# Deformable-convolution block on 8 cores: products folded on GpSimd, weights built on VectorE

## Chip, cores and metric

One Trainium2 chip, 8 cores, one image of the batch on each, with no exchange between them. The metric is the device time in microseconds (us) of the slowest core. Engines: TensorE (PE), VectorE (DVE), ScalarE (ACT), GpSimd (POOL) and SyncE (SP), each with its own instruction stream, tied together by semaphores.

## What is computed

A MetaFormer block on x of 8 x 64 x 16 x 16, float32:

```python
x = x + deformable_conv(_ln_c(x))        # 3x3 taps, 8 channel groups of 8, bilinear sampling
t = _to_tokens(x)
t = t + moe_ffn(_ln_t(t))                # 16 experts, the best 2 of each token
x = _from_tokens(t, x)

# in the deformable convolution, G = 8 groups, KK = 9 taps:
off  = conv2d(x, w_off, b_off)           # where each tap of each group samples
attn = softmax(conv2d(x, w_attn, b_attn), over the taps)
samp = bilinear_sample(x, base + off)
out  = einsum('bgnkhw,bgkhw,ognk->bohw', samp, attn, w_out) + b_out
```

## The kernel before

The 256 tokens of a core are two tiles of 128 tokens, one token a partition. A *unit* is one tap of one tile (18 units: 0 to 8 are tile 0, 9 to 17 tile 1), a *group* is two units (9 groups). Unit 8 and unit 9, so both tiles, share group 4.

Sampling is made of matrix products. The image is cut into five overlapping windows of 4 rows. For each token, tap and channel group there is a weight over 4 x 16 places of a window (row weight times column weight), and the same weights are multiplied with all five windows; a mask then picks the window that the sample lies in. A group passes through these steps:

1. `build(n)` (`build_weights`, L259): `wgt` = row weights `wrow` x column weights `hcol`, 128 x 1024 floats, one `tensor_tensor` with both inputs in SBUF. In the kernel before VectorE builds groups 1, 3, 4 and half of group 0, GpSimd half of group 0 and groups 2, 5, 6, 7, 8.
2. `transposes(u)` (L816): TensorE transposes the weights of a unit in four pieces into a PSUM bank.
3. `evacuate(u)` (L680): ScalarE copies the bank to `wgt_t`, 128 x 512. With three buffers it waits for the products of unit u - 3.
4. `window_products(n)` (L831): 32 matmuls for two units, into one of two pairs of PSUM banks; for n of 2 and more it waits for `pick(n - 2)`.
5. `pick(n)` (L484): VectorE multiplies the products (PSUM) with `mask` into `prod`, 128 x 640: 16 (unit, channel group) x 8 channels x 5 windows.
6. `fold(n)` (L491): VectorE sums the five windows with one `tensor_reduce` into `samp`, 128 x 128. `prod` has two buffers.

GpSimd also computes the column distances (L326), the masks with `pick_mask(j)` (L340), `rstd2` with `token_deviation(j)` (L348) and `gexp` with `gate_exp(j)` (L354). Mask 0 serves units 0 to 8, mask 1 units 9 to 17; so pick(4) is the first that needs mask 1.

When five folds are done, tile 0 goes on while tile 1 is still sampled: `tail_transposes(0)` (L846, L849; TensorE), `tail(0)` (L685, L687; ScalarE), `tail_conv(0)` (L859; the output convolution), on VectorE `residual_norm` (L500 to L514: `x1`, statistics, `y_tok`, with `rstd2` from GpSimd between), `y_transpose` (L865), `y_first` (L693) and `gate_logits` (L871). Then `route` (L524 to L558) finds the two experts and their shares, and `hidden(q)` (L890), `gate_hidden` (L733), VectorE's `hidden` (L596), `expert_out` (L904) and `add_experts` (L615) run in eight quads of experts, four for each tile. `tail_transposes(1)`, which needs all nine folds, stands behind hidden(1) in TensorE's order, and `expert_out(0)` and `tail_conv(1)` behind it.

Each engine works strictly in the order in which its instructions are written; the loops at the end of each engine's function set that order, and all waits are written out by hand. SP and ACT issue all DMAs. PSUM is eight banks: 0 and 1 for the tail, 2 and 3 for transposes, 4 to 7 for the products, then reused by the experts.

Of the kernel before, what the change touches and what calls it, by code (L numbers as in the profile page):

```python
# [19 lines left out]
ALU = mybir.AluOpType  # L20
ACT = mybir.ActivationFunctionType
AX = mybir.AxisListType

CORES = 8
P = 128
B, C, H, W = 8, 64, 16, 16
G, CG, KK = 8, 8, 9
# [5 lines left out]
WINS = -(-(H - 1) // STEP)  # L33
# [4 lines left out]
GROUPS = UNITS // 2  # L38
# [9 lines left out]

WARM = (17, 4)
WGT_BUFS = 4  # L50


COL_PARTS = (((0, 2 * G), (2 * G, 4 * G), (4 * G, SAMPLES)), ((0, 3 * G), (3 * G, 6 * G), (6 * G, SAMPLES)))
# [29 lines left out]
def block_kernel(nc, x_tokens, w_pos, w_xl, positions, small, w_out, gate, gate_bias, w1, w2, w3, out):  # L83
    with ExitStack() as ctx:
        def sb(name, shape, dt=F32):
            return ctx.enter_context(nc.sbuf_tensor(name, shape, dt))

        def sem(name):
            return ctx.enter_context(nc.semaphore(name))
# [52 lines left out]

        wgt = [sb(f"wgt{i}", [P, 2 * G, ROWS, W]) for i in range(WGT_BUFS)]
        wgt_t = [sb(f"wgt_t{i}", [P, PAIRS, P]) for i in range(3)]
        prod = [sb(f"prod{i}", [P, 2 * G, CG, WINS]) for i in range(2)]
        samp = sb("samp", [P, UNITS, G, CG])
        samp_t = sb("samp_t", [P, TILES, OSTEPS, P])

# [82 lines left out]
        s_mm = sem("s_mm")  # L231
        s_pick = sem("s_pick")
        s_samp = sem("s_samp")
        s_st = sem("s_st")
        s_se = sem("s_se")
        s_out = sem("s_out")
# [36 lines left out]
        def group_units(n):  # L273
            return (2 * n, 2 * n + 1)
# [18 lines left out]
        def _(pool):  # L293
# [36 lines left out]
            def build(n, units):  # L330
                wait_build(pool, n, units)
                follow(P, s_wgt[n] if n else s_wgt_second, 1)
                build_weights(nc.gpsimd, n, units).then_inc(s_wgt[n] if n else s_wgt_second, 1)

            def pick_mask(j):
# [6 lines left out]
                    chosen[:, j].rearrange("p (k g) v -> p k g v", g=G),  # L342
                    arec[:, j].unsqueeze(1).unsqueeze(3).broadcast_to([P, KK, G, WINS]), ALU.mult).then_inc(s_mask, 1)

            def token_deviation(j):
                pool.wait_ge(s_norm2[j], NORM2["eps"])
                follow(P, s_rstd2, j + 1)
                nc.gpsimd.tensor_tensor(rstd2[:, j:j + 1], var_eps2[:, j:j + 1], minus_half[:, 0:1],  # L348
                                        ALU.pow).then_inc(s_rstd2, 1)

            def gate_exp(j):
                pool.wait_ge(s_route[j], ROUTE["gdif"])
                follow(P, s_gexp, j + 1)
                nc.gpsimd.tensor_tensor(gexp[:, j], euler[:], gdif[:, j], ALU.pow).then_inc(s_gexp, 1)  # L354
# [8 lines left out]
            col_distances(1, 1)  # L363
            col_distances(1, 2)
            pick_mask(1)
            build(5, group_units(5))
            build(6, group_units(6))
            build(7, group_units(7))
            build(8, group_units(8))
            token_deviation(0)  # L370
            gate_exp(0)
            token_deviation(1)
            gate_exp(1)

        @block.vector
        def _(dve):
# [95 lines left out]
            def build(n, units):  # L472
                wait_build(dve, n, units)
                build_weights(nc.vector, n, units).then_inc(s_wgt[n], 1)

            def pick(n):

                dve.wait_ge(s_mm, 2 * n + 2)
                dve.wait_ge(s_mask, (2 * n + 1) // KK + 1)
                if n >= 2:  # L480
                    dve.wait_ge(s_samp, n - 1)
                bank = MM_BANK + 2 * (n % 2)
                slots = banks[:, bank:bank + 2, :].rearrange("p u (g x) -> p (u g) x", x=SLOT)
                nc.vector.tensor_tensor(  # L484
                    prod[n % 2][:], slots[:, :, 0:CW].rearrange("p s (c v) -> p s c v", v=WINS),
                    mask[:, 2 * G * n:2 * G * (n + 1), :].unsqueeze(2).broadcast_to([P, 2 * G, CG, WINS]),
                    ALU.mult).then_inc(s_pick, 1)

            def fold(n):
                dve.wait_ge(s_pick, n + 1)  # L490
                nc.vector.tensor_reduce(samp[:, 2 * n:2 * n + 2].rearrange("p u g c -> p (u g c)"),  # L491
                                        prod[n % 2][:].rearrange("p s c v -> p (s c) v"), AX.X,
                                        ALU.add).then_inc(s_samp, 1)

            def residual_norm(j, step):

# [72 lines left out]
            row_weights(1)  # L569
            front_sums(1)  # L570

            for n in range(1, GROUPS):
                if n == 6:
                    residual_norm(0, "y")
                if n == 8:
                    for step in route_steps[:ROUTE["gdif"]]:
                        route(0, step)
                pick(n)
                if n not in (5, 6):
                    fold(n - 1)  # L580
                if n in (4, 5):

                    fold(n)
                if n == 5:
                    for step in ("x1", "stats", "moments", "eps"):
                        residual_norm(0, step)
                if n == 1:
                    build(4, group_units(4))
            fold(GROUPS - 1)

            def hidden(q):

# [46 lines left out]
        def _(act):  # L639
# [72 lines left out]
            for n in range(GROUPS):  # L712
                if n + 1 < GROUPS:
                    evacuate(2 * n + 2)
                    if n == 0:
                        row_weights(1)
                        exponentials(1)
                    evacuate(2 * n + 3)
                if n < 3:
                    col_weights(1, n)  # L720
                if n == 3:

                    nc.scalar.activation(silu_warm[:], cst[:, 0:1], ACT.Silu)
                if n == 5:
                    tail(0)
                if n == 6:
                    y_first(0)

            def gate_hidden(q):
# [13 lines left out]
        def _(pe):  # L743
# [108 lines left out]
            def tail_conv(j):  # L852
                pe.wait_ge(s_se, 2 * j + 2)
                pe.wait_ge(s_wo, 16)
                pe.wait_ge(s_ones, 1)
                for s in range(OSTEPS):
                    k = P if s < OSTEPS - 1 else C + 1
                    for half in HALVES:
                        last = nc.tensor.matmul(banks[half, OUT_BANK, OUT_COLS], samp_t[0:k, j, s, half], wo[0:k, s, :],  # L859
                                                start=(s == 0), stop=(s == OSTEPS - 1))  # L860
                last.then_inc(s_out, 1)
# [6 lines left out]
            def gate_logits(j):  # L868
                pe.wait_ge(s_ych, j + 1)
                pe.wait_ge(s_gate_in, 32)  # L870
                nc.tensor.matmul(banks[:, OUT_BANK, GATE_COLS], y_ch[0:C, j], gw[:], start=True,  # L871
                                 stop=True).then_inc(s_gate, 1)
# [39 lines left out]
            for n in range(GROUPS):  # L912
                if n + 1 < GROUPS:
                    transposes(2 * n + 2)
                    transposes(2 * n + 3)
                if n == 6:
                    tail_conv(0)
                if n == 7:
                    y_transpose(0)
                window_products(n)  # L920
                if n == 5:
                    tail_transposes(0)
                if n == 7:
                    gate_logits(0)
            for q in range(TILES * QUADS):
                hidden(q)
                if q == 1:
# [66 lines left out]
```

## Time and profile before

| | |
|---|---|
| median of 3 runs | 68.67 us (68.64 to 69.27) |
| profiled execution | 69.04 us |
| its span, first to last instruction of the slowest core (core 1) | 66.5 us |
| spans of all cores | 63.6 to 66.5 us |
| busy on core 1: PE, DVE, ACT, POOL | 50.9, 51.8, 28.3, 25.6 us |

The profile is of one execution. A row of a timeline gives start and duration in us, then engine, line and operation, the tile written and the tiles read, the shape, and how many instructions are merged in the row; in brackets stands how long the engine had been idle and which instruction released it. Durations of pipelined neighbours overlap a little, so from one start to the next start is often less than a duration. The granted clock is that of TensorE, as a share of 2.4 GHz.

### The profile page before, as it was taken

The page shows a single profiled execution, that of the slowest core. Times are in us where ns is not written, and L with a number is a line of the kernel's source. Part 1 is how long each engine was busy: PE and PEld are TensorE (multiplying, and loading weights), DVE is VectorE, ACT ScalarE, POOL GpSimd, SP SyncE. Part 2 cuts the span into 40 slices and gives each one's busy share as a digit, 9 for nine tenths or more (in the row PEclk, how much of TensorE's full clock was granted, in tenths as well). Part 3 has the DMA queues.
Part 4 walks back from the last instruction along what each step waited for, and adds up shares of the span by engine and source line. Part 5 has one row for each costly group of instructions (what it writes and reads, how often), then busy time and mean ns, then how long its engine had stood idle before and what let it go on. Part 6 is the DMA issues. An engine that isn't in the chain of part 4 may idle for free.

```text
span 66.5 us, 2016 instructions; the slowest of 8 cores (63.6 to 66.5 us)
## 1 busy us (share of the span) xinstructions
PE 50.9 (76%) x799; PEld 43.5 (65%) x799; DVE 51.8 (78%) x143; ACT 28.3 (43%) x61; POOL 25.6 (38%) x33
## 2 busy tenths in 40 slices
PE   3989096079979990499999999995894899759510
PEld 2756095069678980489888898994683899648400
DVE  4846829999999999930879646699995869999780
ACT  0703008991299887036973734306403133330200
POOL 5183007778969889999800020030003003000000
PEclk9999999975799999856999999999999999999996
DMA  0789899920000000000000000000000000000000
GB/s 0 164 45 298 181 237 191 277 58 0 0 0 0 0 15 0 0 0 0 0 10 0 5 0 0 10 0 0 0 10 0 0 0 0 10 20 0 0 0 20
DMA packets 1552, 2.57 MB, mean 39 GB/s; under 512 B 772, under 2 KB 1160, under 8 KB 1416
## 3 DMA queue, kind: packets, MB, share of 16 engines
q1 hardware_dynamic: 1392, 2.43, 17.1%
q8 instruction: 6, 0.10, 0.7%
q10 hardware_dynamic: 152, 0.02, 0.3%
q14 instruction: 2, 0.02, 0.1%
HBM read 2.39 MB, written 0.07 MB: 37 GB/s over the span
## 4 chain that ended last, share of the span: by engine, by line
DVE 47%; PE 26%; issue 10%; DMA 10%; ACT 2%; SPq 1%; POOL 1%; DVEq 0%
DMA wxl<-in_w_xl 10%; PE banks L831 9%; PE banks L816 7%; DVE samp L491 7%; DVE wgt L259 7%; DVE acc L615 6%; DVE prod L484 5%; DVE hid L596 4%; PE banks L890 3%; DVE hrow L427 3%; DVE wrow L457 3%; PE banks L774 2%; ACT silu L733 2%; PE banks L859 1%; PE banks L904 1%
## 5 line engine op out<-in xcount | busy, mean ns | idle before, releaser
L816 PE MATMUL banks<-ident,wgt 128*128 128x128 f32 x72 | 10.9, 296 | 5.3 <-DVE wgt L259 5.0
L680 ACT ACTIVATE wgt_t<-banks 128x512 f32<-128x512 f32 x18 | 10.6, 594 | 9.5 <-PE banks L816 5.3
L831 PE MATMUL banks<-win,wgt_t 128*64 128x80 f32 x288 | 12.9, 247 | 0.0
L816 PEld LDWEIGHTS banks<-ident,wgt 128*128 128x128 f32 x72 | 8.4, 150 | 6.7 <-DVE wgt L259 5.3
L831 PEld LDWEIGHTS banks<-win,wgt_t 128*64 128x64 f32 x288 | 11.5, 147 | 1.3 <-issue 0.8
L259 POOL TENSOR_TENSOR wgt<-wrow,hcol 128x1024 f32<-128x1024 f32 (+1 forms) x6 | 12.0, 2028 | 0.4 <-DVE wrow L457 0.4
L484 DVE TENSOR_TENSOR prod<-banks,mask 128x640 f32<-128x640 f32 x9 | 7.3, 814 | 4.3 <-PE banks L831 4.3
L733 ACT ACTIVATE silu<-banks 128x512 f32<-128x512 f32 x8 | 4.8, 597 | 11.5 <-PE banks L890 11.5
L890 PE MATMUL banks<-y_ch,w12s 64*128 64x128 f32 x128 | 9.0, 283 | 0.0
L890 PEld LDWEIGHTS banks<-y_ch,w12s 64*128 64x128 f32 x128 | 7.7, 187 | 0.6
L326 POOL TENSOR_TENSOR hcol<-px,cst 128x384 f32<-128x384 f32 (+2 forms) x5 | 5.9, 1193 | 5.5 <-DVE amax L437 4.9
L491 DVE TENSOR_REDUCE samp<-prod 128x128 f32<-128x640 f32 x9 | 7.1, 808 | 0.0
L904 PE MATMUL banks<-w3s,hid 128*64 128x64 f32 x128 | 5.5, 228 | 1.9 <-DVE hid L596 1.9
L904 PEld LDWEIGHTS banks<-w3s,hid 128*64 128x64 f32 x128 | 4.4, 137 | 3.0 <-DVE hid L596 2.6
L596 DVE TENSOR_TENSOR hid<-silu,banks 128x512 f32<-128x512 f32 x8 | 5.4, 680 | 1.2 <-ACT silu L733 1.2
L259 DVE TENSOR_TENSOR wgt<-wrow,hcol 128x1024 f32<-128x1024 f32 (+1 forms) x4 | 6.1, 1525 | 0.0
L615 DVE SCALAR_TENSOR_TENSOR acc<-banks,disp,acc 128x64 f32<-128x64 f32 x28 | 6.0, 274 | 0.0
L348 POOL TENSOR_TENSOR rstd<-var_eps,minus_half 128x1 f32<-128x1 f32 x2 | 1.1, 550 | 12.5 <-DVE var_eps L510 12.5
L665 ACT ACTIVATE hcol<-hcol 128x384 f32<-128x384 f32 (+2 forms) x6 | 3.1, 517 | 4.3 <-DVE hcol L434 4.3
L747 PE MATMUL banks<-warm 128*128 128x256 bf16 x21 | 4.0, 366 | 1.1 <-DVE warm L377 1.1
L354 POOL TENSOR_TENSOR gexp<-euler,gdif 128x1 f32<-128x1 f32 x2 | 1.1, 548 | 8.7 <-DVE gdif L533 8.7
L747 PEld LDWEIGHTS banks<-warm 128*128 128x128 bf16 x21 | 2.7, 135 | 1.9 <-DVE warm L377 1.1
(98 smaller groups left out, 64.7 us busy)
## 6 DMA issues: line engine op xcount, KB each, us to landing
w12s<-in_w SPq DMA_DIRECT2D x2, 512.0 KB, 9.4
w3s<-in_w SPq DMA_DIRECT2D x1, 512.0 KB, 9.5
wxl<-in_w_xl SPq DMA_DIRECT2D x1, 360.0 KB, 6.6
wp<-in_w_pos SPq DMA_DIRECT2D x1, 180.0 KB, 4.5
wo<-in_w_out SPq DMA_DIRECT2D x1, 160.0 KB, 10.1
x_tok<-in_x SPq DMA_DIRECT2D x1, 64.0 KB, 1.9
out_tokens<-result SPq DMA_DIRECT2D x2, 32.0 KB, 1.5
cst<-in_small ACTq DMA_DIRECT2D x1, 20.0 KB, 4.5
```

Of the source, the lines that this page charges most:

```text
L259: return eng.tensor_tensor(wgt[n % WGT_BUFS][:, lo:hi], wrow[:, s, :].unsqueeze(3).broadcast_to(shape), hcol[:, s, :].unsqueeze(2).broadca ...
L484: nc.vector.tensor_tensor(prod[n % 2][:], slots[:, :, 0:CW].rearrange("p s (c v) -> p s c v", v=WINS), mask[:, 2 * G * n:2 * G * (n + 1), ...
L491: nc.vector.tensor_reduce(samp[:, 2 * n:2 * n + 2].rearrange("p u g c -> p (u g c)"), prod[n % 2][:].rearrange("p s c v -> p (s c) v"), AX ...
L596: nc.vector.tensor_tensor(hid[q % 2][:], silu[q % 2][:], banks[:, H2_BANK + q % 2, :], ALU.mult).then_inc(s_hid, 1)
L615: nc.vector.scalar_tensor_tensor(acc[:, j, e % 2], src, disp[:, j, e:e + 1], x1[:, j] if e == 0 else acc[:, j, e % 2], ALU.mult, ALU.add). ...
L680: nc.scalar.activation(wgt_t[u % 3][:], banks[:, TR_BANK + u % 2, :] .rearrange("p (a t) -> p a t", a=PAIRS), ACT.Copy).then_inc(s_ev, 1)
L733: nc.scalar.activation(silu[q % 2][:], banks[:, H1_BANK + q % 2, :], ACT.Silu).then_inc(s_silu, 1)
L747: nc.tensor.matmul(banks[:, MM_BANK, 0:2 * P], warm[:, 0:P], warm[:, 0:2 * P], start=True, stop=True)
L816: last = nc.tensor.transpose(banks[:, TR_BANK + u % 2, P * a:P * (a + 1)], wgt[n % WGT_BUFS][:, g:g + 2].rearrange("p g r w -> p (g r w)") ...
L831: last = nc.tensor.matmul(slots[half, :, 0:CW], wgt_t[u % 3][:, a, half], win[:, a], start=True, stop=True)
L890: last = nc.tensor.matmul(banks[:, bank + q % 2, P * i:P * (i + 1)], w12[rows, e, :], y_ch[rows, j], start=True, stop=True)
L904: last = nc.tensor.matmul(banks[half, EO_BANK + q % 2, C * i:C * (i + 1)], hid[q % 2][:, tokens], w3s[:, QUAD * (q % QUADS) + i, :], start ...
```

## The change

GpSimd no longer builds groups 5 to 8; VectorE does, four groups ahead of the pick, and group 4 ahead of pick(1). VectorE no longer folds; GpSimd does, with three dependent additions: windows 0, 1 plus windows 2, 3 (256 results a partition), the two halves (128), and window 4 (128). `prod` has three buffers instead of two. The tail of tile 0 moves later in the orders of TensorE, ScalarE and VectorE, `gate_logits(0)` behind the last products, and the first routing steps behind the last pick. On GpSimd, token_deviation(0) stands behind fold(5), gate_exp(0) behind fold(7) and ahead of fold(8).

```diff
--- before.py
+++ after.py
@@ -48,6 +48,7 @@
 
 WARM = (17, 4)
 WGT_BUFS = 4
+PROD_BUFS = 3
 
 
 COL_PARTS = (((0, 2 * G), (2 * G, 4 * G), (4 * G, SAMPLES)), ((0, 3 * G), (3 * G, 6 * G), (6 * G, SAMPLES)))
@@ -142,7 +143,9 @@
 
         wgt = [sb(f"wgt{i}", [P, 2 * G, ROWS, W]) for i in range(WGT_BUFS)]
         wgt_t = [sb(f"wgt_t{i}", [P, PAIRS, P]) for i in range(3)]
-        prod = [sb(f"prod{i}", [P, 2 * G, CG, WINS]) for i in range(2)]
+        prod = [sb(f"prod{i}", [P, 2 * G, CG, WINS]) for i in range(PROD_BUFS)]
+        half_sum = sb("half_sum", [P, 2 * G * CG, 2])
+        near_sum = sb("near_sum", [P, 2 * G * CG])
         samp = sb("samp", [P, UNITS, G, CG])
         samp_t = sb("samp_t", [P, TILES, OSTEPS, P])
 
@@ -231,6 +234,7 @@
         s_mm = sem("s_mm")
         s_pick = sem("s_pick")
         s_samp = sem("s_samp")
+        s_halves = sem("s_halves")
         s_st = sem("s_st")
         s_se = sem("s_se")
         s_out = sem("s_out")
@@ -342,6 +346,18 @@
                     chosen[:, j].rearrange("p (k g) v -> p k g v", g=G),
                     arec[:, j].unsqueeze(1).unsqueeze(3).broadcast_to([P, KK, G, WINS]), ALU.mult).then_inc(s_mask, 1)
 
+            def fold(n):
+
+                pool.wait_ge(s_pick, n + 1)
+                values = prod[n % PROD_BUFS][:].rearrange("p s c v -> p (s c) v")
+                pool.wait_ge(s_halves, 2 * n)
+                nc.gpsimd.tensor_tensor(half_sum[:], values[:, :, 0:2], values[:, :, 2:4], ALU.add).then_inc(s_halves, 1)
+                pool.wait_ge(s_halves, 2 * n + 1)
+                nc.gpsimd.tensor_tensor(near_sum[:], half_sum[:, :, 0], half_sum[:, :, 1], ALU.add).then_inc(s_halves, 1)
+                pool.wait_ge(s_halves, 2 * n + 2)
+                nc.gpsimd.tensor_tensor(samp[:, 2 * n:2 * n + 2].rearrange("p u g c -> p (u g c)"), near_sum[:],
+                                        values[:, :, 4], ALU.add).then_inc(s_samp, 1)
+
             def token_deviation(j):
                 pool.wait_ge(s_norm2[j], NORM2["eps"])
                 follow(P, s_rstd2, j + 1)
@@ -363,12 +379,13 @@
             col_distances(1, 1)
             col_distances(1, 2)
             pick_mask(1)
-            build(5, group_units(5))
-            build(6, group_units(6))
-            build(7, group_units(7))
-            build(8, group_units(8))
+            for n in range(6):
+                fold(n)
             token_deviation(0)
+            fold(6)
+            fold(7)
             gate_exp(0)
+            fold(8)
             token_deviation(1)
             gate_exp(1)
 
@@ -477,20 +494,14 @@
 
                 dve.wait_ge(s_mm, 2 * n + 2)
                 dve.wait_ge(s_mask, (2 * n + 1) // KK + 1)
-                if n >= 2:
-                    dve.wait_ge(s_samp, n - 1)
+                if n >= PROD_BUFS:
+                    dve.wait_ge(s_samp, n - PROD_BUFS + 1)
                 bank = MM_BANK + 2 * (n % 2)
                 slots = banks[:, bank:bank + 2, :].rearrange("p u (g x) -> p (u g) x", x=SLOT)
                 nc.vector.tensor_tensor(
-                    prod[n % 2][:], slots[:, :, 0:CW].rearrange("p s (c v) -> p s c v", v=WINS),
+                    prod[n % PROD_BUFS][:], slots[:, :, 0:CW].rearrange("p s (c v) -> p s c v", v=WINS),
                     mask[:, 2 * G * n:2 * G * (n + 1), :].unsqueeze(2).broadcast_to([P, 2 * G, CG, WINS]),
                     ALU.mult).then_inc(s_pick, 1)
-
-            def fold(n):
-                dve.wait_ge(s_pick, n + 1)
-                nc.vector.tensor_reduce(samp[:, 2 * n:2 * n + 2].rearrange("p u g c -> p (u g c)"),
-                                        prod[n % 2][:].rearrange("p s c v -> p (s c) v"), AX.X,
-                                        ALU.add).then_inc(s_samp, 1)
 
             def residual_norm(j, step):
 
@@ -569,24 +580,18 @@
             row_weights(1)
             front_sums(1)
 
+            build(4, group_units(4))
             for n in range(1, GROUPS):
+                pick(n)
+                if n == 6:
+                    for step in ("x1", "stats", "moments", "eps"):
+                        residual_norm(0, step)
+                if n + 4 < GROUPS:
+                    build(n + 4, group_units(n + 4))
                 if n == 6:
                     residual_norm(0, "y")
-                if n == 8:
-                    for step in route_steps[:ROUTE["gdif"]]:
-                        route(0, step)
-                pick(n)
-                if n not in (5, 6):
-                    fold(n - 1)
-                if n in (4, 5):
-
-                    fold(n)
-                if n == 5:
-                    for step in ("x1", "stats", "moments", "eps"):
-                        residual_norm(0, step)
-                if n == 1:
-                    build(4, group_units(4))
-            fold(GROUPS - 1)
+            for step in route_steps[:ROUTE["gdif"]]:
+                route(0, step)
 
             def hidden(q):
 
@@ -721,9 +726,9 @@
                 if n == 3:
 
                     nc.scalar.activation(silu_warm[:], cst[:, 0:1], ACT.Silu)
-                if n == 5:
+                if n == 6:
                     tail(0)
-                if n == 6:
+                if n == 7:
                     y_first(0)
 
             def gate_hidden(q):
@@ -914,14 +919,13 @@
                     transposes(2 * n + 2)
                     transposes(2 * n + 3)
                 if n == 6:
+                    tail_transposes(0)
+                window_products(n)
+                if n == 6:
                     tail_conv(0)
                 if n == 7:
                     y_transpose(0)
-                window_products(n)
-                if n == 5:
-                    tail_transposes(0)
-                if n == 7:
-                    gate_logits(0)
+            gate_logits(0)
             for q in range(TILES * QUADS):
                 hidden(q)
                 if q == 1:
```

## Rows read from the trace of the kernel before

**Rows 1.** The chain that ended last, from the page: shares by engine

```profile
DVE 47%; PE 26%; issue 10%; DMA 10%; ACT 2%; SPq 1%; POOL 1%; DVEq 0%
```

**Rows 2.** Timeline of TensorE on core 1: start us, us, what, count

```profile
23.77 1.33 PE L831 MATMUL banks<-win,wgt_t 128*64 128x80 f32 x32
27.45 1.68 PE L816 MATMUL banks<-ident,wgt 128*128 128x128 f32 x8 [2.35 <-DVE wgt L259]
29.05 2.35 PE L831 MATMUL banks<-win,wgt_t 128*64 128x80 f32 x32
...
36.06 0.66 PE L846 MATMUL banks<-ident,samp 128*128 128x128 f32 x4
36.55 0.27 PE L849 MATMUL banks<-ident,samp 128*64 128x128 f32 x1
...
37.67 0.80 PE L859 MATMUL banks<-wo,samp_t 128*64 128x64 f32 x20
...
43.57 2.06 PE L890 MATMUL banks<-y_ch,w12s 64*128 64x128 f32 x32
46.43 0.66 PE L846 MATMUL banks<-ident,samp 128*128 128x128 f32 x4 [0.80 <-DVE samp L491]
...
48.04 0.80 PE L859 MATMUL banks<-wo,samp_t 128*64 128x64 f32 x20 [0.23 <-ACT samp_t L687]
```

**Rows 3.** Timeline of VectorE on core 1, the stretch of the first groups

```profile
14.97 1.17 DVE L259 TENSOR_TENSOR wgt<-wrow,hcol 128x1024 f32<-128x1024 f32 x1
...
23.38 0.77 DVE L484 TENSOR_TENSOR prod<-banks,mask 128x640 f32<-128x640 f32 x1
24.07 0.80 DVE L491 TENSOR_REDUCE samp<-prod 128x128 f32<-128x640 f32 x1
24.80 2.59 DVE L259 TENSOR_TENSOR wgt<-wrow,hcol 128x1024 f32<-128x1024 f32 x1
```

**Rows 4.** Timeline of GpSimd on core 1, operations with two inputs

```profile
11.25 1.34 POOL L326 TENSOR_TENSOR hcol<-px,cst 128x640 f32<-128x640 f32 x1
...
23.61 0.82 POOL L340 TENSOR_TENSOR mask<-chosen,arec 128x360 f32<-128x360 f32 x1 [0.65 <-DVE arec L470]
24.39 1.92 POOL L259 TENSOR_TENSOR wgt<-wrow,hcol 128x1024 f32<-128x1024 f32 x1
26.27 2.91 POOL L259 TENSOR_TENSOR wgt<-wrow,hcol 128x1024 f32<-128x1024 f32 x1
```

**Rows 5.** Stretches of core 1: us, busy of each engine, granted clock, DMA

```profile
27.40:31.40 4.00, 3.95 (x41) 3.51 (x42) 1.45 (x2) 1.48 (x3) 4.00 (x3) 0.57 0.00 0
```

**Rows 6.** Timeline of TensorE on core 2, the same groups

```profile
26.66 1.09 PE L816 MATMUL banks<-ident,wgt 128*128 128x128 f32 x8 [2.53 <-DVE wgt L259]
27.69 1.33 PE L831 MATMUL banks<-win,wgt_t 128*64 128x80 f32 x32
```

**Rows 7.** Timeline of VectorE on core 1, normalization, routing, tile 1

```profile
38.52 0.22 DVE L500 TENSOR_TENSOR x<-banks,x_tok 128x64 f32<-128x64 f32 x1 [0.83 <-PE banks L859]
38.77 0.23 DVE L504 BATCH_NORM_STATS2 stats<-x 128x6 f32<-128x64 f32 x1
...
40.08 0.35 DVE L514 TENSOR_SCALAR y_tok<-x,moments,rstd 128x128 f32<-128x128 f32 x1 [0.67 <-POOL rstd L348]
...
43.58 0.16 DVE L524 TENSOR_TENSOR logit<-banks,gb 128x16 f32<-128x16 f32 x1
...
49.78 0.22 DVE L500 TENSOR_TENSOR x<-banks,x_tok 128x64 f32<-128x64 f32 x1
```

**Rows 8.** Timeline of GpSimd on core 1, a select and a power

```profile
1.18 0.29 POOL L298 TENSOR_SCALAR_AFFINE_SELECT ident<-ident 128x128 f32<-128x128 f32 x1 [0.17 <-POOL euler L296]
...
44.22 0.55 POOL L354 TENSOR_TENSOR gexp<-euler,gdif 128x1 f32<-128x1 f32 x1 [4.18 <-DVE gdif L533]
```

**Rows 9.** Timeline of ScalarE on core 1, the tail of tile 0

```profile
36.86 0.60 ACT L685 ACTIVATE samp_t<-banks 128x512 f32<-128x512 f32 x1 [0.44 <-PE banks L849]
37.36 0.26 ACT L687 ACTIVATE samp_t<-banks 64x128 f32<-64x128 f32 x1
```

## The prediction

> **What bounds the kernel now.** I read the chain of waits first: VectorE holds 47% of it and TensorE 26% [rows 1], so in the group loop I looked at which of the two waits for the other. TensorE's timeline shows one large hole: the transposes of group 4 start at 27.45 us after a wait of 2.35 us for a weight build, although the products before them began at 23.77 and take 1.28 (1.33 with the overlapped end), that is to 25.05 [rows 2]. VectorE's timeline says why: build(4) stands behind pick(1) and fold(0), starts at 24.80 and takes 2.59 us, where build(1) took 1.17 [rows 3]. GpSimd's timeline gives the rest [rows 4]: its own build ran from 24.39 to 26.31; VectorE's build ended 1.08 us after that, at 27.39, which is one undisturbed build; and GpSimd's next build, issued at 26.27, took 2.91 us, because it stood until 27.39 and then took its usual 1.8. So a build on VectorE and an operation of GpSimd that reads the same memory run one after the other, whoever came first. I call this taking turns. A pick does not take part: at 23.38 beside GpSimd's mask it took 0.77, and the mask its 0.82.
>
> The hole has a second price. After it the granted clock of core 1 is 0.57 for 27.4 to 31.4 [rows 5], near the lower level of 1.2 GHz; eight transposes take 1.68 us and the products 2.35 [rows 2]. Core 2 had the same hole (2.53) and stayed at 2.4 GHz, with 1.09 and 1.33 [rows 6]. So a stall of 2.5 us drops the clock on some cores only. On core 1 hole and drop cost 2.35 + 0.59 + 1.02, about 4 us.
>
> **What the change removes and adds.** VectorE loses nine folds, some 0.74 each from start to next start [rows 3], and gains builds 5 to 8. GpSimd loses these four builds and gains nine folds of three additions, of 256, 128 and 128 results a partition, each waiting for the one before. Build(4) moves ahead of pick(1): issued at 23.38, where pick(1) stands now, it ends at 24.47, before TensorE needs it at 25.05. The hole goes. A third product buffer lets pick(n) wait for fold(n-3). GpSimd and SP issue no new DMAs, and none is moved.
>
> *An addition on GpSimd.* No row shows one this small. Undisturbed rows with two inputs are 360 results in 0.82, 640 in 1.34 and 1024 in 1.92 us [rows 4]. The outer two give 1.66 ns a result and 0.22 us fixed: 0.65 for 256, 0.44 for 128. The slope from 360 to 640 gives 0.63 and 0.39, that from 640 to 1024 gives 0.76 and 0.57; these are the bounds. The handover between dependent additions lies between 0.03 (a dependent pair on VectorE, 38.74 to 38.77 [rows 7]) and 0.17 (GpSimd's idle time before its first select [rows 8]); I take 0.10. A fold alone is 0.65 + 0.44 + 0.44 + 2 x 0.10 = 1.73 us, the value in the middle of a smooth line through all sizes; bounds 1.47 and 2.24.
>
> In the third addition one input is every fifth float, 20 bytes apart, and no row shows GpSimd reading so. The Trainium skill (GPSIMD Engine Reference, Performance pitfalls for Q7 kernels) puts a step above 8 bytes at about 2.9 cycles an element instead of 1.9; by it an estimate for 128 results is 0.1 us more a fold, and the sum would end about 0.6 us higher.
>
> *The group loop on core 1, worked.* Mask(1), ready at 23.61 and 0.82 long, waits its turn behind build(4) and ends at 25.27. Pick(1) runs 24.47 to 25.21. From here I set picks of 0.74, builds of 1.09 (start to next start) and the additions in order, with turns between builds and additions:
> build(5) 25.27 to 26.36; first addition of fold(0) to 27.01; pick(2) to 27.10; build(6) to 28.19; rest of fold(0) to 29.17; pick(3), which waits for fold(0), to 29.95; two additions of fold(1) to 30.36; build(7) to 31.45; end of fold(1) 31.89; pick(4) to 32.67; two additions of fold(2) to 33.08; build(8) to 34.17; end of fold(2) 34.61, of fold(3) 36.34, of fold(4) 38.07.
> TensorE needs 2.3 us a group (1.03 and 1.28, rows 2 and 6) and has its weights and picks in time: from 25.05 it is through transposes(14, 15) near 33.0. There tail_transposes(0) waits for five folds, until F = 38.1, and everything of TensorE is queued behind it. In place of the hole of 2.35 us comes one of 5.1.
>
> *The tail of tile 0.* After so long a wait I expect all cores to drop, as some did after 2.5. tail_transposes(0) takes 0.76 at full clock (36.06 to 36.82 [rows 2]), the products 1.28; with the ratios of the drop now (1.68/1.09 and 2.35/1.33, about 1.65 for the first) 1.27 and 2.28. Half of products(6) are done at F + 2.5. Then, new, ScalarE's evacuate(15), which waits for that half, stands ahead of tail(0): 0.6, and 0.76 [rows 9] with 0.1 overlapped; tail_conv(0) 0.80 with its handovers. It ends at E = F + 4.65 = 42.75 (F + 3.64 at full clock). In the old order transposes(14, 15) covered this stall of TensorE; that cover is gone, and it costs 0.8 at full clock. Behind E, x1 to y_tok takes 1.9 (38.52 to 40.43 [rows 7]) and lies under 2.3 of transposes(16, 17) and products(7); fold(5) is over by then, so token_deviation(0) is not late. y_transpose 0.25, products(8) 1.26, gate_logits 0.32: E + 4.1. Pick(8) holds VectorE to E + 4.6, logit to gdif takes 0.5 (from 43.58 [rows 7], gexp starting at 44.22 [rows 8]): E + 5.1. gate_exp(0) ends at E + 5.72 (0.55, and fold(7) was over at E + 4.8). Only behind it comes fold(8), so tail_transposes(1) start at S = E + 5.81 + 1.73 = 50.3, while TensorE has been through hidden(0) and hidden(1) (2.06) since E + 6.2. Now S is 46.43 [rows 2].
>
> *What comes back.* Now x1 of tile 1 starts at 49.78 [rows 7], 3.35 us after S, because VectorE still folds at S and then routes ahead of hid(1). After the change routing runs while fold(8) does, and x1 waits only for tail_conv(1), whose end lies at S + 2.41 (48.04 + 0.80 [rows 2]). That gives back 0.94 us. Behind x1 the order is the old one.
>
> **Sum.** x1 comes at 50.3 + 2.4 = 52.7 instead of 49.78, + 2.9 us. In general it moves by E + f - 41.6, where f is the time of one fold. The profiled execution took 69.04 (span 66.5 and 2.5 around it): 71.9. The median of the three runs is 0.37 below that, so 71.6.
>
> **Rivals.** All as times against the median.
> *Faster: short additions slip in beside the builds and take no turns.* Folds then run from 24.4 without pause, the fifth ends at 24.4 + 5 x 1.73 = 33.05, when TensorE arrives; no drop, E = 36.7, x1 at 46.6, 3.2 earlier: 65.5. It decides at F + f = 37.9 (clock kept): with f = 1.73 the fifth fold must end before 36.2. For it: an addition is a third as long as a build. Against it: builds on the two engines took turns to within 0.1 us. Chance 0.14.
> *About even: folds of 1.47 us, clock kept.* The same table with 0.63, 0.39 and 0.03 gives F = 36.8, E = 40.5, + 0.4: 69.1. For it: core 2 kept its clock after 2.5 us. Against it: this wait would be 3.9. Chance 0.12.
> *Fold as computed, clock kept:* E = 41.75, + 1.9: 70.6. Chance 0.13.
> *Long folds,* 0.76, 0.57, 0.57 and 0.17: F = 40.4, E = 45.05, + 5.7; and fold(7) then ends at E + 6.0, 0.9 behind gdif, which makes up to 75.3. For it: rows of two floats, and of one float, are short for a first and a third addition. Against it: the three rows lie within 0.06 us of one line. Chance 0.18.
> *The forecast,* folds near 1.73 with turns and a drop, 70.9 to 73.0: chance 0.43.
>
> **Numbers.** Faster by over 1% is the first rival, 0.14; within 1% (about what a measurement of this kernel can tell from no change) the second, 0.12; slower the other three, 0.74. The range is 68.4 to 74.5: below it lies the faster rival, above it 0.06 of the long folds. The forecast's own range is 70.9 to 73.0.
>
> **What would show it.** Right: transposes of group 4 without a wait; builds 5 to 8 on VectorE well over 1.17 where a fold runs; a TensorE wait of about 5 us ahead of tail_transposes(0), ended by GpSimd's samp; a granted clock well below 1 after it; a second, shorter wait ahead of tail_transposes(1). Wrong: builds at 1.1 to 1.2 beside running additions, folds below 1.4 us, or no long wait ahead of tail_transposes(0).

## The result and the profile after

The changed kernel takes 71.87 us (median of four runs, 71.51 to 72.04) beside 68.97 for the kernel before: ratio 1.0405, 95% interval 1.0315 to 1.0496. Forecast were 71.6 us and + 2.9 us; + 2.9 us was measured. Times here and below are medians of all executions, while the ratios leave out those that a lower clock of some cores made longer, so a quotient of two medians can differ a little from the ratio. The profiled execution took 72.04 us, its slowest core is now core 7.

Parts 1, 2 and 4 of the page after (core 7; busy us and share of each engine, the granted clock in tenths over 40 slices, and the shares of the chain by engine):

```profile
span 70.2 us, 2043 instructions; the slowest of 8 cores (67.8 to 70.2 us)
PE 54.2 (77%) x799; PEld 45.5 (65%) x799; DVE 49.8 (71%) x138; ACT 28.2 (40%) x61; POOL 35.2 (50%) x56
PEclk9999999755589999999995555999999999999999
PE 29%; POOL 25%; DVE 20%; DMA 9%; issue 8%; ACT 4%; SPq 1%; POOLq 0%; DVEq 0%; ACTq 0%
```

In the chain of waits of the slowest core GpSimd went from 1% [rows 1] to 25%, VectorE from 47% to 20%.

The steps were worked for core 1, so its rows answer. Its build(4) starts 0.22 us later than in the profile of before (23.60 against pick(1)'s 23.38 [rows 3]); I take that off wherever the two are compared. TensorE on core 1:

```profile
25.25 1.10 PE L821 MATMUL banks<-ident,wgt 128*128 128x128 f32 x8
...
32.20 1.30 PE L821 MATMUL banks<-ident,wgt 128*128 128x128 f32 x8
37.53 0.66 PE L851 MATMUL banks<-ident,samp 128*128 128x128 f32 x4 [4.03 <-POOL samp L358]
...
38.23 2.35 PE L836 MATMUL banks<-win,wgt_t 128*64 128x80 f32 x32
40.91 1.16 PE L864 MATMUL banks<-wo,samp_t 128*64 128x64 f32 x20 [0.33 <-ACT samp_t L692]
...
49.70 0.66 PE L851 MATMUL banks<-ident,samp 128*128 128x128 f32 x4 [1.53 <-POOL samp L358]
```

The hole ahead of group 4 [rows 2] is gone: 25.25 has no wait. In its place stand 4.03 us of waiting for the fifth fold, then products at the low clock (2.35 instead of 1.33), and a second wait of 1.53 us for fold(8). The granted clock behind the first wait is 0.62 on core 1 (start and end of the stretch, its length, busy time of PE, PEld, DVE, ACT and POOL, then the clock and the DMA):

```profile
37.53:42.00 4.47, 4.13 (x58) 3.63 (x58) 0.82 (x1) 1.24 (x3) 1.47 (x3) 0.62 0.00 0
```

GpSimd and VectorE on core 1 say why TensorE waits:

```profile
25.41 1.73 POOL L354 TENSOR_TENSOR half_sum<-prod 128x256 f32<-128x256 f32 x1
27.21 0.40 POOL L356 TENSOR_TENSOR near_sum<-half_sum 128x128 f32<-128x128 f32 x1
27.70 1.38 POOL L358 TENSOR_TENSOR samp<-near_sum,prod 128x128 f32<-128x128 f32 x1
...
35.78 0.62 POOL L354 TENSOR_TENSOR half_sum<-prod 128x256 f32<-128x256 f32 x1
36.48 0.40 POOL L356 TENSOR_TENSOR near_sum<-half_sum 128x128 f32<-128x128 f32 x1
36.96 0.52 POOL L358 TENSOR_TENSOR samp<-near_sum,prod 128x128 f32<-128x128 f32 x1
...
47.41 0.55 POOL L370 TENSOR_TENSOR gexp<-euler,gdif 128x1 f32<-128x1 f32 x1 [0.40 <-DVE gdif L544]
47.92 0.63 POOL L354 TENSOR_TENSOR half_sum<-prod 128x256 f32<-128x256 f32 x1
```

```profile
23.60 1.17 DVE L263 TENSOR_TENSOR wgt<-wrow,hcol 128x1024 f32<-128x1024 f32 x1
...
27.29 1.40 DVE L263 TENSOR_TENSOR wgt<-wrow,hcol 128x1024 f32<-128x1024 f32 x1
...
42.12 0.23 DVE L511 TENSOR_TENSOR x<-banks,x_tok 128x64 f32<-128x64 f32 x1 [0.67 <-PE banks L864]
...
52.16 0.22 DVE L511 TENSOR_TENSOR x<-banks,x_tok 128x64 f32<-128x64 f32 x1
```

Fold(0) meets builds, fold(4) (from 35.78) meets none. The same third addition takes 1.38 and 0.52, the first 1.73 and 0.62. At 27.29 VectorE's build(6) finds the second addition running (27.21 to 27.61) and takes 1.40 instead of about 1.2; the third addition, issued at 27.70, then stands until the build is through. So each of the builds 5 to 8 puts 0.86 to 1.1 us on one addition, while the builds themselves take 1.21 to 1.40: GpSimd pays for most of the turns.

### The profile page after: what moved, and what is told of

The parts are those of the page before. It is cut to its first block, busy times and chain, and to the rows that moved or that the text cites. A ratio compares the mean times of both kernels' runs of the same rounds, so it can differ in the third digit from the quotient of the medians.

```text
span 70.2 us, 2043 instructions; the slowest of 8 cores (67.8 to 70.2 us)
## 1 busy us (share of the span) xinstructions
PE 54.2 (77%) x799; PEld 45.5 (65%) x799; DVE 49.8 (71%) x138; ACT 28.2 (40%) x61; POOL 35.2 (50%) x56
## 4 chain that ended last, share of the span: by engine, by line
PE 29%; POOL 25%; DVE 20%; DMA 9%; issue 8%; ACT 4%; SPq 1%; POOLq 0%; DVEq 0%; ACTq 0%
DMA wxl<-in_w_xl 9%; POOL samp L358 9%; POOL half_sum L354 8%; PE banks L821 7%; PE banks L779 6%; PE banks L836 5%; DVE acc L620 5%; POOL near_sum L356 4%; PE banks L895 3%; PE banks L864 3%; DVE wrow L474 3%; POOL mask L344 3%; PE banks L851 3%; DVE hid L601 2%; ACT silu L738 2%
## 5 line engine op out<-in xcount | busy, mean ns | idle before, releaser
L821 PE MATMUL banks<-ident,wgt 128*128 128x128 f32 x72 | 12.1, 316 | 2.7 <-DVE wgt L263 2.7
L821 PEld LDWEIGHTS banks<-ident,wgt 128*128 128x128 f32 x72 | 9.2, 162 | 4.5 <-DVE wgt L263 2.8
L263 DVE TENSOR_TENSOR wgt<-wrow,hcol 128x1024 f32<-128x1024 f32 (+1 forms) x8 | 9.9, 1241 | 0.1
L358 POOL TENSOR_TENSOR samp<-near_sum,prod 128x128 f32<-128x128 f32 x9 | 7.3, 807 | 0.7
L354 POOL TENSOR_TENSOR half_sum<-prod 128x256 f32<-128x256 f32 x9 | 6.8, 754 | 0.3 <-DVE prod L501 0.3
L851 PE MATMUL banks<-ident,samp 128*128 128x128 f32 x8 | 1.8, 361 | 5.2 <-POOL samp L358 5.2
L752 PE MATMUL banks<-warm 128*128 128x256 bf16 x21 | 4.9, 420 | 1.1 <-DVE warm L394 1.1
L851 PEld LDWEIGHTS banks<-ident,samp 128*128 128x128 f32 x8 | 1.1, 179 | 5.6 <-POOL samp L358 5.6
```

What stands on the lines that cost most here:

```text
L263: return eng.tensor_tensor(wgt[n % WGT_BUFS][:, lo:hi], wrow[:, s, :].unsqueeze(3).broadcast_to(shape), hcol[:, s, :].unsqueeze(2).broadca ...
L354: nc.gpsimd.tensor_tensor(half_sum[:], values[:, :, 0:2], values[:, :, 2:4], ALU.add).then_inc(s_halves, 1)
L358: nc.gpsimd.tensor_tensor(samp[:, 2 * n:2 * n + 2].rearrange("p u g c -> p (u g c)"), near_sum[:], values[:, :, 4], ALU.add).then_inc(s_sa ...
L821: last = nc.tensor.transpose(banks[:, TR_BANK + u % 2, P * a:P * (a + 1)], wgt[n % WGT_BUFS][:, g:g + 2].rearrange("p g r w -> p (g r w)") ...
```

## Experiments

All ratios are to the kernel before on the same chip. The theory: builds on VectorE and additions on GpSimd take turns, so the fifth fold is late; that wait, the drop of the clock behind it, and fold(8) behind gate_exp(0) are the loss, less what the vanished hole gives. The main rival: three dependent additions a group are too slow by themselves.

**1. One part alone: build(4) first.**

```diff
+            build(4, group_units(4))
             for n in range(1, GROUPS):
...
-                if n == 1:
-                    build(4, group_units(4))
```

> The kernel before with one part of the change alone: build(4) stands ahead of pick(1) on VectorE; GpSimd still builds groups 5 to 8 and VectorE still folds, in two product buffers. By the theory the hole of 2.35 us ahead of the transposes of group 4 goes, and with it the drop of the clock where there was one (1.6 us on core 1); GpSimd's mask(1) and its builds come 0.85 us later and still in time (build(5) at 27.2, needed at 27.35). 2.5 to 4 us a core: 65 to 66.4 us, ratio 0.945 to 0.965. Rival: the later GpSimd builds only move the hole to group 5 or 6, or the tail is bound elsewhere: ratio 0.99 to 1.01.

Measured: 65.73 us, ratio 0.965 (0.955 to 0.976); on another chip (experiment 9) 65.12 and 0.944 (0.933 to 0.956). TensorE and GpSimd on core 1:

```profile
24.79 1.09 PE L815 MATMUL banks<-ident,wgt 128*128 128x128 f32 x8
```

```profile
24.95 7.59 POOL L259 TENSOR_TENSOR wgt<-wrow,hcol 128x1024 f32<-128x1024 f32 x4
```

Group 4 no longer waits, and GpSimd's four builds go through in 7.59 us instead of 8.56, since none of VectorE's stands among them; VectorE's folds beside them keep 0.80 to 0.82 us, so they take no turns. This one line alone is worth 3.5% on one chip and 5.6% on the other. By 1.0405/0.965 the rest of the change together costs about 8%, an estimate across two chips; its other parts (the third product buffer, the moved tail) were not added to this kernel one by one.

**2. The builds taken out from under the folds.**

```diff
                 if n + 4 < GROUPS:
-                    build(n + 4, group_units(n + 4))
+                    wait_build(dve, n + 4, group_units(n + 4))
+                    nc.vector.tensor_tensor(
+                        wgt[(n + 4) % WGT_BUFS][:, 0:1], wrow[:, 0:1, :].unsqueeze(3).broadcast_to([P, 1, ROWS, W]),
+                        hcol[:, 0:1, :].unsqueeze(2).broadcast_to([P, 1, ROWS, W]),
+                        ALU.mult).then_inc(s_wgt[n + 4], 1)
```

> The changed kernel, but builds 5 to 8 on VectorE write 64 of their 1024 weights (the rest of the buffer keeps old weights, so this part of the computation is left out). Everything else, folds on GpSimd too, is as changed. By the theory of taking turns, folds 0 to 4 then run without standing, 1.66 us each: fold(4) ends near 33.7 on core 1 instead of 37.5, TensorE waits under 0.7 us ahead of tail_transposes(0), the clock keeps 1.00 there, and the whole comes to 0.965 to 0.985 of the kernel before. Rival, that three dependent additions a group are too slow by themselves, with or without builds beside them: fold(4) within 0.7 us of 37.5, a wait of 3 to 4 us stays, ratio 1.03 to 1.04.

The kernel leaves out most of builds 5 to 8: they write 64 of their 1024 weights. Measured: 67.49 us, ratio 0.979 (0.969 to 0.989). GpSimd and TensorE on core 1:

```profile
31.40 0.64 POOL L354 TENSOR_TENSOR half_sum<-prod 128x256 f32<-128x256 f32 x1
...
32.60 0.52 POOL L358 TENSOR_TENSOR samp<-near_sum,prod 128x128 f32<-128x128 f32 x1
```

```profile
33.17 0.65 PE L855 MATMUL banks<-ident,samp 128*128 128x128 f32 x4 [0.56 <-POOL samp L358]
...
33.87 1.33 PE L840 MATMUL banks<-win,wgt_t 128*64 128x80 f32 x32
```

From the start of fold(0) to the end of fold(4) are 8.54 us (24.58 to 33.12) against 12.07 (25.41 to 37.48): 3.53 us less, four times 0.88. TensorE waits 0.56 us and keeps its clock (products 1.33, granted 1.00). Taking turns is what makes the folds late; the rival falls. Even unhindered, nine folds on GpSimd bring nothing over experiment 1 (0.965), where VectorE folds.

**3. fold(8) ahead of gate_exp(0).**

```diff
             fold(7)
-            gate_exp(0)
             fold(8)
+            gate_exp(0)
```

> The changed kernel with fold(8) ahead of gate_exp(0) on GpSimd. By the theory the wait ahead of tail_transposes(1) falls from 1.53 us to about 0.4, the routing comes about 1 us later, and 0.6 to 0.9 us of the end is won: ratio about 1.03 where the changed kernel has 1.04. Rival: the later routing holds hid(1) and the first expert sums on VectorE, so x1 of tile 1 does not move: within 0.2 us of the changed kernel, 1.04.

Measured: 70.82 us, ratio 1.027 (1.016 to 1.038). TensorE and VectorE on core 1:

```profile
48.78 0.66 PE L851 MATMUL banks<-ident,samp 128*128 128x128 f32 x4 [0.67 <-POOL samp L358]
```

```profile
41.75 0.22 DVE L511 TENSOR_TENSOR x<-banks,x_tok 128x64 f32<-128x64 f32 x1 [0.83 <-PE banks L864]
...
51.52 0.21 DVE L511 TENSOR_TENSOR x<-banks,x_tok 128x64 f32<-128x64 f32 x1
```

The second wait fell from 1.53 to 0.67 us. From x1 of tile 0 to x1 of tile 1 it takes 9.77 instead of 10.04, so only 0.27 us of that arrives, where 0.6 to 0.9 were expected: gexp comes later, and hid(1) and the expert sums on VectorE now end last there. Both theories have a share. The ratio lies below that of the changed kernel, but the intervals overlap.

**4 and 5. Work for TensorE in the wait,** 18 matmuls, then 34.

```diff
                 if n == 6:
+                    pe.wait_ge(s_pick, 5)
+                    keep_warm(18)
                     tail_transposes(0)
```

> The changed kernel with 18 matmuls of nothing (bf16, into a bank that is free then) ahead of tail_transposes(0), where TensorE waits 3.7 to 4 us; the order is otherwise the same. By the theory the clock stays at 1.00 behind the wait, the time from the start of tail_transposes(0) to x1 of tile 0 falls from 4.6 to about 3.65, and the whole by 0.9 to 1.0 us: ratio about 1.026. Rival, that the drop costs nothing because ScalarE's evacuation sets that stretch: no change, 1.04.

> The changed kernel with 34 matmuls of nothing in place of the 18 of the earlier run, of which 18 took 2.13 us and left 2.04 us of the wait idle; 34 take 4.0 us, about the whole wait. By the theory that the drop follows idleness of TensorE, the products of group 6 take 1.33 us instead of 2.4 and x1 of tile 0 follows the start of tail_transposes(0) by 3.65 us instead of 4.6 to 5.4; the whole is 0.7 to 1.0 us below the changed kernel (ratio near 1.03), less what the matmuls overrun the wait. Rival: the drop comes whatever TensorE does there: 2.4 us and 1.04 or more.

Measured: with 18, 72.51 us and 1.058 (1.049 to 1.067); with 34, 70.67 and 1.020 (0.994 to 1.046). TensorE on core 1, with 18 and with 34:

```profile
32.50 2.13 PE L752 MATMUL banks<-warm 128*128 128x256 bf16 x18
36.66 0.66 PE L851 MATMUL banks<-ident,samp 128*128 128x128 f32 x4 [2.04 <-POOL samp L358]
...
37.36 2.40 PE L836 MATMUL banks<-win,wgt_t 128*64 128x80 f32 x32
```

```profile
32.52 3.88 PE L752 MATMUL banks<-warm 128*128 128x256 bf16 x34
36.70 0.66 PE L851 MATMUL banks<-ident,samp 128*128 128x128 f32 x4 [0.30 <-POOL samp L358]
...
37.39 1.33 PE L836 MATMUL banks<-win,wgt_t 128*64 128x80 f32 x32
39.56 0.80 PE L864 MATMUL banks<-wo,samp_t 128*64 128x64 f32 x20 [0.84 <-ACT samp_t L692]
```

I had counted 0.2 us for each of these matmuls, as the 17 at the start of the kernel before take (3.40 us in all); here they take 0.12, so 18 left 2.04 us idle and the clock dropped all the same (granted 0.62 from 36.6 to 41.1 on core 1), on seven of the eight cores: my expectation for that run missed. Its ratio lies above that of the changed kernel, but the intervals touch; if the run was slower, the traces do not show why. With the whole wait filled the products take 1.33 us, on all eight cores (granted 1.00 on core 1), and on core 1 the conv ends 3.66 us after the start of tail_transposes(0) instead of 4.54: the drop follows idleness and costs this stretch 0.9 us. The interval of the whole is too wide to show that in the time.

**6. The folds back on VectorE.**

```diff
-            for n in range(6):
-                fold(n)
             token_deviation(0)
-            fold(6)
-            fold(7)
             gate_exp(0)
-            fold(8)
...
+            def fold(n):
+                dve.wait_ge(s_pick, n + 1)
+                nc.vector.tensor_reduce(samp[:, 2 * n:2 * n + 2].rearrange("p u g c -> p (u g c)"),
+                                        prod[n % PROD_BUFS][:].rearrange("p s c v -> p (s c) v"), AX.X,
+                                        ALU.add).then_inc(s_samp, 1)
...
                 if n == 6:
                     residual_norm(0, "y")
+                fold(n)
```

> The changed kernel with the folds back on VectorE, right behind each pick and build; VectorE still builds groups 4 to 8, GpSimd does neither, three product buffers and the new order of the tail stay. By the theory VectorE needs 2.6 us a group (0.74, 1.09, 0.74), the fifth fold ends near 35.5 on core 1 (37.5 with GpSimd's folds), and fold(8) no longer stands behind gate_exp(0), so tail_transposes(1) follow hidden(1) at once: 3 to 4 us below the changed kernel, ratio 0.98 to 1.00. Rival: that VectorE's builds, and not where the folds are, made the change slow, since VectorE now has all the work: ratio 1.03 or more.

Measured: 68.40 us, ratio 0.998 (0.971 to 1.026). VectorE and TensorE on core 1:

```profile
33.05 1.22 DVE L263 TENSOR_TENSOR wgt<-wrow,hcol 128x1024 f32<-128x1024 f32 x1
34.18 0.82 DVE L491 TENSOR_REDUCE samp<-prod 128x128 f32<-128x640 f32 x1
```

```profile
35.05 0.66 PE L842 MATMUL banks<-ident,samp 128*128 128x128 f32 x4 [1.90 <-DVE samp L491]
...
35.74 1.33 PE L827 MATMUL banks<-win,wgt_t 128*64 128x80 f32 x32
```

VectorE doing both jobs, with GpSimd idle in this stretch, is faster than the two sharing them, though VectorE now sets the pace (2.6 us a group) and TensorE waits 1.90 us. Behind that wait core 1 keeps its clock; on five of the eight cores it drops (products 2.08 to 2.40). So the changed kernel loses because GpSimd folds under VectorE's builds, and not because VectorE builds. But moving the builds to VectorE brings nothing either: experiment 1, where GpSimd makes them, has 0.965. GpSimd folding while it also builds was not tried.

**7. The fifth window in the second addition.**

```diff
-... near_sum[:], half_sum[:, :, 0], half_sum[:, :, 1]
+... near_sum[:], half_sum[:, :, 0], values[:, :, 4]
-... samp[...], near_sum[:], values[:, :, 4]
+... samp[...], near_sum[:], half_sum[:, :, 1]
```

> The changed kernel with the fifth window, the operand whose floats lie 20 bytes apart, added in the second addition instead of the third (half_sum then has two buffers). If the wide step costs time on GpSimd, the second addition goes from 0.40 to 0.52 us and the third from 0.52 to 0.40, and the time stays. Rival: the third is longer for its place or its output: it stays 0.52 and the second 0.40.

Measured: 71.98 us, a single execution without a ratio. GpSimd on core 1:

```profile
33.77 0.58 POOL L358 TENSOR_TENSOR near_sum<-half_sum,prod 128x128 f32<-128x128 f32 x1
34.43 0.46 POOL L360 TENSOR_TENSOR samp<-near_sum,half_sum 128x128 f32<-128x128 f32 x1
```

The addition with the 20-byte step is the longer one in either place, 0.58 and 0.52 for 128 results, so the step costs time; but the other one is 0.46 or 0.40, so the cost is not a fixed 0.12, and the expected 0.52 and 0.40 were missed by 0.06 each. Partners at different steps seem to add something; that stays open.

**8. The tail of tile 0 back in its old place** (TensorE's, ScalarE's and VectorE's order of before, the rest as changed).

> The changed kernel with the tail of tile 0 where it stood before the change, on TensorE, ScalarE and VectorE (tail_transposes(0) behind the products of group 5, tail_conv(0) ahead of those of group 6, gate_logits(0) ahead of those of group 8); builds on VectorE and folds on GpSimd as changed. One reading of the prediction: the moved tail lost the cover of ScalarE's tail(0), so the old order gives 0.8 us back, ratio near 1.03. The other reading: the fifth fold comes at the same time, TensorE only reaches the wait 1.1 us earlier, and transposes(14, 15), done under the wait in the new order, now follow it (1.03 us) in place of the stall of 0.84: 0.2 to 0.6 us slower, ratio 1.045 to 1.055.

Measured: 72.63 us, ratio 1.062 (1.049 to 1.074), above that of the changed kernel and a little above both readings; the intervals just touch. TensorE on core 1:

```profile
36.84 1.11 PE L851 MATMUL banks<-ident,samp 128*128 128x128 f32 x4 [5.23 <-POOL samp L358]
...
37.96 1.91 PE L821 MATMUL banks<-ident,wgt 128*128 128x128 f32 x8
39.80 1.34 PE L864 MATMUL banks<-wo,samp_t 128*64 128x64 f32 x20
```

TensorE only reaches the wait sooner (5.23 instead of 4.03) and has the transposes of group 7 still to do behind it, at the low clock (1.91). From the start of tail_transposes(0) to x1 of tile 0 the old place is 0.25 us shorter (4.34 against 4.59), but to x1 of tile 1 it is 1.0 us longer (15.65 against 14.63), about the length of those transposes. Where the fifth fold is late, the new place of the tail is the better one on core 1.

**9. The best version, and one fold on GpSimd.** Experiment 1 with fold(7) alone given to GpSimd:

```diff
             token_deviation(0)
+            fold(7)
             gate_exp(0)
...
-                if n not in (5, 6):
+                if n not in (5, 6, 8):
                     fold(n - 1)
```

> The kernel before with build(4) ahead of pick(1), as in the first experiment (ratio 0.965), and one fold alone on GpSimd: fold(7), by the three additions, where no build stands on VectorE. By the theory that additions on GpSimd cost nothing where no build takes turns with them and the sum is not waited for, fold(7) takes 1.66 us beside pick(8) and fold(8), tail_transposes(1) start 0.7 us earlier on VectorE's account, and hid(0) and the routing too: 0.6 to 0.9 us below the first experiment, ratio 0.952 to 0.957. Rival: gate_exp(0) behind fold(7) holds the routing and gives it back: 0.963 to 0.970.

> The kernel of the first experiment again (build(4) ahead of pick(1), nothing else changed), to be compared on one chip with the next run: ratio 0.96 to 0.97.

> The same with fold(7) on GpSimd, again. If one fold on GpSimd without builds beside it is worth what the trace of core 1 says (the start of tail_transposes(1) and x1 of tile 1 both 1.1 us earlier, of which 0.46 us is the start of the core), it lies 0.5 to 1.0 us below the run before it: ratio 0.945 to 0.96. Rival: it is worth nothing and the difference between the earlier runs was the chip: within 0.3 us of the run before it.

Measured: 63.84 us and ratio 0.933 (0.924 to 0.942), better than expected, but the expectation started from the 0.965 of another chip. In the second comparison, on one chip, experiment 1 has 65.12 us and 0.944 (0.933 to 0.956), again below what was expected, and the version with fold(7) has 64.74 us and no interval; its two lowest times are 63.47 and 63.56 us, where experiment 1 has 64.33 at its lowest. GpSimd and TensorE on core 1, first comparison:

```profile
38.24 0.63 POOL L351 TENSOR_TENSOR half_sum<-prod 128x256 f32<-128x256 f32 x1 [2.98 <-DVE prod L498]
...
39.43 0.52 POOL L355 TENSOR_TENSOR samp<-near_sum,prod 128x128 f32<-128x128 f32 x1
```

```profile
41.06 0.66 PE L861 MATMUL banks<-ident,samp 128*128 128x128 f32 x4 [0.21 <-DVE samp L505]
```

The wait ahead of tail_transposes(1) falls from 0.80 [rows 2] to 0.21 us and VectorE reaches hid(0) one fold sooner. What the fold is worth stands between x1 of tile 0 and x1 of tile 1, here on core 1 of experiment 1 and, behind it, of the version with fold(7):

```profile
34.26 0.23 DVE L500 TENSOR_TENSOR x<-banks,x_tok 128x64 f32<-128x64 f32 x1 [0.72 <-PE banks L858]
...
45.53 0.21 DVE L500 TENSOR_TENSOR x<-banks,x_tok 128x64 f32<-128x64 f32 x1
```

```profile
33.74 0.23 DVE L514 TENSOR_TENSOR x<-banks,x_tok 128x64 f32<-128x64 f32 x1 [0.72 <-PE banks L874]
...
44.42 0.22 DVE L514 TENSOR_TENSOR x<-banks,x_tok 128x64 f32<-128x64 f32 x1
```

That is 11.27 against 10.68 us, and the same to 0.02 us on every core and in both pairs of traces: 0.6 us. The lowest times differ by 0.9 us; part of that lies outside the cores' spans (last section) and is not the fold. This version is faster than the kernel before by 7% and, by the two ratios, than the changed one by 10%, and it has the same three additions on GpSimd, in a stretch where no build stands and nothing waits for them.

## Why the prediction was right, and where it was not

The time, the sign and the mechanism were right. That the sum meets the time so closely is luck: it was made for core 1, and four terms of it were off and cancelled. Core 1 moved by 2.2 us up to x1 of tile 1 (52.16 less 0.22, less 49.78 [rows 7]), 0.75 less than forecast; its start came 0.22 later; the slowest core is another, with a span 1.3 longer (70.2 against 68.9); and around the span lie 1.84 us (72.04 less 70.2) where the sum had 2.5. By its steps, on core 1 (after the shift of 0.22):

- *The hole goes:* right. Mask(1) ends at 25.44 (forecast 25.49) and group 4 is not waited for. Experiment 1 shows this step by itself.
- *Taking turns:* right, shown by experiment 2. One turn fell the other way: I let build(6) go ahead of fold(0)'s second addition; the addition got in first. One sign came out weak: builds 5 to 8 were to take well over 1.17 us, and took 1.21, 1.40, 1.28 and 1.29, where builds with GpSimd idle take 1.21 to 1.22 (experiment 6). The turns show on the additions.
- *A fold:* 1.73 forecast, 1.66 measured from one fold's start to the next one's (34.12 to 35.78): 0.63, 0.40 and 0.52 with 0.08 between, against 0.65, 0.44, 0.44 and 0.10. The third was 0.12 us longer than the second. This agrees with the Trainium skill's rule on steps above 8 bytes (GPSIMD Engine Reference, Performance pitfalls for Q7 kernels), by which the estimate was 0.1. Experiment 7 agrees in direction, with 0.06 to 0.18.
- *F, the fifth fold:* 38.3 forecast with the shift, 37.53 measured, the forecast 0.76 too late: five shorter folds are 0.35 of it, the rest lies in the turns. TensorE arrived at 33.5 instead of 33.2, so the wait is 4.03 and not 5.1. This is the first mis-sized term.
- *The drop on all cores:* right. The products of group 6 take 2.27 to 2.40 us on each of the eight. Experiment 5 shows that the idleness brings it.
- *F to E:* 4.65 forecast, 4.59 measured on core 1 (37.53 to 42.12, the start of x1). But on core 7 it is 5.37 (37.80 to 43.17), as the low clock (granted 0.50 from 37.8 to 43.0) lasts there through the conv (1.34) and beyond:

```profile
37.80 1.12 PE L851 MATMUL banks<-ident,samp 128*128 128x128 f32 x4 [3.66 <-POOL samp L358]
...
41.79 1.34 PE L864 MATMUL banks<-wo,samp_t 128*64 128x64 f32 x20 [0.32 <-ACT samp_t L692]
43.05 1.40 PE L821 MATMUL banks<-ident,wgt 128*128 128x128 f32 x8
```

- *Core 1 as the slowest:* not said, but used, and wrong. On core 7 x1 of tile 1 comes at 53.42, 1.26 us behind core 1; 0.78 of that is the longer low clock. The choice of the core mattered more than any term. Before, the hole had dropped the clock on cores 0, 1, 3 and 4; there x1 of tile 1 comes 2.2 to 2.9 us later than before (each core's own shift ahead of build(4), at most 0.52 us on these, taken off). On the other four, which get back the hole but no drop, it comes 4.0 to 5.0 us later. What made core 1 slow before is in part what the change gives back.
- *2.5 us around the span:* taken over from the kernel before, and 0.7 too much. Why it shrank no run shows (last section).
- *E to x1 of tile 1:* 9.95 forecast, 10.04 measured (42.12 to 52.16), with gexp's end, fold(8) and the wait of TensorE (1.4 forecast, 1.53 measured) each in place; that x1 follows S by 2.4 too (2.46).
- *The cover lost by the moved tail, 0.8:* the stall is there (0.84 in experiments 2 and 5), but as a price of the move it was wrong. By experiment 8 the move is a gain on core 1, because TensorE does group 7's transposes under the wait.
- *The rivals:* additions that slip in beside the builds are excluded by experiment 2; long folds and a kept clock by the rows.

## What to carry to other kernels

Swapping work between two engines that take turns at the same memory is not judged by busy time: look whether the moved pieces run at the same time as a large operation of the other, and what waits for their sum. Do each half of such a change alone; here one line of it, an earlier place for one build, gave the gain, and the rest together was a loss. A forecast worked on the slowest core alone can meet another core at the end: work a core of each kind. Work on the slower engine is free in stretches where the other runs nothing that conflicts and where its result is not next on the path, as fold(7) was.

## What was not expected

A single build in an earlier place gave 3.5% on one chip and 5.6% on another; the two intervals just touch. The hole of 2.35 us by itself is 3.4%, hole and drop together, about 4 us, are 5.8%.

The cores of one chip differ in what drops their clock. A wait of 1.90 us (experiment 6) dropped it on five of eight cores; one of 2.0 to 2.2 us with TensorE busy for 2.13 us just before (18 matmuls) on seven; 3.7 to 4.2 us (the changed kernel) on all eight; and waits of up to 0.7 us (experiment 2) on none. GpSimd's additions of 128 results vary from 0.40 to 0.60 us, with the steps of their operands.

The time of an execution less the span of its slowest core is 2.3 to 2.6 us in the kernel before and in experiment 1, and 1.8 to 2.1 us in all other kernels here, the one with fold(7) alone included. The pages of the latter count three packets on one instruction queue (q14), those of the former two; that this is the cause is not shown. So about 0.5 us of any difference in time between the two sorts lies outside the cores' spans.
